# The turned tiles' evacuation moved ahead of the next step's activation, in a feed-forward stage

### What is the reference?

```python
x = L0_attn_x                                   # 2 x 1024 x 256, float32
x = x + _layernorm(_L0_attn_ref(_layernorm(x), ...))   # 16 heads of 128
x = x + _layernorm(_L0_ffn_ref(_layernorm(x), ...))    # the stage of this change
x = x + _layernorm(_L1_attn_ref(_layernorm(x), ...))   # 16 heads of 16, causal
x = x + _layernorm(_L1_ffn_ref(_layernorm(x), ...))    # 16 experts and a shared one
return x

def _L0_ffn_ref(x, gate_w, up_w, down_w, gate_s, up_s, down_s):
    g = jnp.einsum('th,ih->ti', xf, gate_w) * gate_s   # 256 -> 704
    u = jnp.einsum('th,ih->ti', xf, up_w) * up_s
    hdn = jax.nn.silu(g) * u
    out = jnp.einsum('ti,hi->th', hdn, down_w) * down_s
```

### Which lines change?

The copy of a turned group (ScalarE) and its subtraction (VectorE) stood behind the SiLU and the product of the step after the turn. They now stand at the end of the turn's own step, ahead of that SiLU and that product. TensorE's and GpSimd's programs are the same, and so is the order of the banks.

```diff
--- before.py
+++ after.py
@@ -1028,10 +1028,6 @@
                 act.wait_ge(self.first_in, 48)
                 for s in range(STEPS):
                     silu(s)
-                    if s - 1 in X_TURN:
-                        take_hi(before, "x", X_TURN[s - 1])
-                    if s - 1 in NEXT_TURN:
-                        take_hi(after, "next", NEXT_TURN[s - 1])
                     split_hidden(s)
                     if s % 2 == 0 and s // 2 + 1 < N_FFN0:
                         split_hi(s // 2 + 1)
@@ -1039,12 +1035,16 @@
                         before.normalise_acc(act, 3)
                     if s in (X2_ACT, X3_ACT):
                         before.normalise_x(act, 2 + int(s == X3_ACT))
+                    if s in X_TURN:
+                        take_hi(before, "x", X_TURN[s])
                     if s in COPY:
                         copy_out(COPY[s])
                     if s in NEXT_ACC_ACT:
                         after.normalise_acc(act, NEXT_ACC_ACT[s])
                     if s in NEXT_X_ACT:
                         after.normalise_x(act, NEXT_X_ACT[s])
+                    if s in NEXT_TURN:
+                        take_hi(after, "next", NEXT_TURN[s])
                 copy_out(3)
 
             @block.gpsimd
@@ -1099,16 +1099,14 @@
                 before.stats_acc(dve, 3)
                 for s in range(STEPS):
                     product(s)
-                    if s - 1 in X_TURN:
-                        before.take_lo(dve, X_TURN[s - 1], slot(("x", X_TURN[s - 1])))
-                    if s - 1 in NEXT_TURN:
-                        after.take_lo(dve, NEXT_TURN[s - 1], slot(("next", NEXT_TURN[s - 1])))
                     if s % 2 == 0 and s // 2 + 2 < N_FFN0:
                         scale_down(s // 2 + 2)
                     if s in (ACC2_ADD - 1, ACC3_ADD - 1):
                         before.add(dve, 2 + int(s == ACC3_ADD - 1))
                     if s in (ACC2_ADD, ACC3_ADD):
                         before.stats_x(dve, 2 + int(s == ACC3_ADD))
+                    if s in X_TURN:
+                        before.take_lo(dve, X_TURN[s], slot(("x", X_TURN[s])))
                     if s in NEXT_ACC:
                         dve.wait_ge(copied, NEXT_ACC[s] + 1)
                         after.stats_acc(dve, NEXT_ACC[s])
@@ -1116,6 +1114,8 @@
                         after.add(dve, NEXT_ADD[s])
                     if s in NEXT_STATS:
                         after.stats_x(dve, NEXT_STATS[s])
+                    if s in NEXT_TURN:
+                        after.take_lo(dve, NEXT_TURN[s], slot(("next", NEXT_TURN[s])))
```

### Where does the old version spend its time?

The page is one execution under the profiler, slowest core; times in us unless marked ns, Lnnn a source line. Parts: engine busy times, 40 slices in busy tenths (PEclk is TensorE's granted clock), DMA queues, the critical chain, the costliest instruction groups (busy, mean ns, idle before and its releaser), DMA issues. The chain is left out here.

```text
span 2339.7 us, 36944 instructions
## 1 busy us (share of the span) xinstructions
PE 2173.9 (93%) x12840; PEld 1748.8 (75%) x12840; DVE 1509.4 (65%) x2660; ACT 1178.1 (50%) x2137; POOL 540.7 (23%) x543
## 2 busy tenths in 40 slices
PE   4999999999999999999999989778999896999996
PEld 3888888888888888888888878534555454888885
DVE  4776676676666667666766853466565663566665
ACT  3555565565555546545654655346555554333333
POOL 3022031031021020120220134313333333233323
PEclk7999999999999999999999999879998985899998
DMA  2020010010010010100200010100000000000001
GB/s 78 1 39 2 1 39 2 1 39 2 1 39 2 14 27 1 39 2 1 39 28 1 10 44 1 39 1 6 3 3 3 1 1 21 15 21 27 20 20 37
DMA packets 36667, 39.13 MB, mean 17 GB/s; under 512 B 7568, under 2 KB 33040, under 8 KB 36496
## 3 DMA queue, kind: packets, MB, share of 16 engines
q1 hardware_dynamic: 36496, 36.83, 6.0%
HBM read 34.71 MB, written 2.10 MB: 16 GB/s over the span
## 5 line engine op out<-in xcount | busy, mean ns | idle before, releaser
L735 ACT ACTIVATE attn_probT_hi<-psum 128x512 fp32r<-128x512 f32 x512 | 278.3, 595 | 305.5 <-PE psum L621 305.5
L777 DVE TENSOR_REDUCE attn_neg_max<-psum 128x1 f32<-128x1024 f32 x256 | 313.2, 1224 | 179.8 <-PE psum L81 179.1
L823 DVE TENSOR_TENSOR attn_probT_lo<-psum,attn_probT_hi 128x512 fp32r<-128x512 f32 x512 | 327.6, 681 | 38.0 <-ACT attn_probT_hi L735 38.0
L714 ACT ACTIVATE attn_prob<-psum,attn_neg_max 128x1024 f32<-128x1024 f32 x256 | 286.7, 1120 | 7.2 <-DVE attn_neg_max L777 7.2
L621 PE MATMUL psum<-ident_sb,attn_prob 128*128 128x128 f32 x2048 | 267.1, 273 | 20.8 <-ACT attn_prob L714 11.3
L621 PEld LDWEIGHTS psum<-ident_sb,attn_prob 128*128 128x128 f32 x2048 | 237.5, 140 | 61.6 <-DVE attn_probT_lo L823 13.2
L552 POOL TENSOR_TENSOR attn_v_lo<-x_sb,attn_v_hi 128x512 fp32r<-128x512 f32 x64 | 82.0, 1281 | 768.1 <-ACT attn_v_hi L743 768.1
L1809 ACT ACTIVATE attn_probT<-psum 128x512 f32<-128x512 f32 (+3 forms) x384 | 166.8, 488 | 150.4 <-PE psum L1708 146.1
L81 PE MATMUL psum<-attn_probT_hi,attn_v_hi 128*128 128x512 f32 x512 | 212.6, 415 | 0.6 <-DVE attn_probT_lo L823 0.6
L1880 DVE TENSOR_REDUCE attn_peaks<-psum 128x1 f32<-128x512 f32 (+1 forms) x256 | 156.4, 653 | 77.0 <-PE psum L1692 43.2
L81 PE MATMUL psum<-attn_probT_lo,attn_v_hi 128*128 128x512 f32 x512 | 201.6, 394 | 0.0
(11 more groups left out here) (209 smaller groups left out, 4929.6 us busy)
## 6 DMA issues: line engine op xcount, KB each, us to landing
moe_staged<-in_moe_w SPq DMA_DIRECT2D x18, 384.0 KB, 3.0
acc_sb<-in_x SPq DMA_DIRECT2D x4, 512.0 KB, 5.4
x_sb<-in_wq_codes SPq DMA_DIRECT2D x8, 256.0 KB, 2.6
x_sb<-in_wq_scales SPq DMA_DIRECT2D x32, 64.0 KB, 2.9
x_sb<-in_wk_codes SPq DMA_DIRECT2D x8, 256.0 KB, 3.9
x_sb<-in_wk_scales SPq DMA_DIRECT2D x32, 64.0 KB, 4.6
x_sb<-in_wv_codes SPq DMA_DIRECT2D x8, 256.0 KB, 5.1
x_sb<-in_wv_scales SPq DMA_DIRECT2D x32, 64.0 KB, 5.4
```

Of the source, the lines that this page charges most:

```text
L714: nc.scalar.activation(prob[:, i % 2, :], scores(i).rearrange("p a b -> p (a b)"), ACT.Exp, bias=neg_max[:, i % 2:i % 2 + 1], accum_out=to ...
L735: nc.scalar.activation(probT[0][:, g % 2, half_tile * GT:(half_tile + 1) * GT, j * P:(j + 1) * P], ring(use).rearrange("p (t n) -> p t n", ...
L777: nc.vector.tensor_reduce(neg_max[:, i % 2:i % 2 + 1], scores(i), AX.XY, ALU.max, negate=True).then_inc(max_ready, 1)
L823: nc.vector.tensor_tensor(to[1], ring(use).rearrange("p (t n) -> p t n", n=P), f32(to[0]), ALU.subtract).then_inc(ring_free, 1)
```

### How fast was the old version?

| | us |
|---|---|
| median of 3 | 2345.43 |
| lowest, highest | 2341.46, 2352.32 |
| the profiled execution | 2341.46 |
| its span in the profile | 2339.7 |

### What was expected?

In the first feed-forward stage, nearly gapless TensorE was taken to set the path: four new gaps of 3.4 us, less a 0.85 us wait, add 12.8 us to 2345.4 us, giving 2358.2 us, range 2351 to 2368.

### What happened to the run time?

Slower: a run takes 0.76% more time than it did.

The kernel after the change took 2363.03 us (median of 6 runs, 2362.38 to 2370.41), the kernel before 2347.94 us (median of 6, 2337.92 to 2352.45). The ratio is 1.0076, with a 95% interval of 1.0049 to 1.0102: slower by 0.0076 x 2347.9 = 17.8 us, with 11.5 to 24 us as the interval. (The means of the six runs, 2364.4 and 2346.7 us, give that ratio; the medians lie 15.1 us apart.) The two profiled executions have spans of 2339.7 and 2362.6 us, 22.9 us apart.

A forecast was written before the change was run, and what follows sets the result against it.

The forecast's parts named there:

- The chain and the size of the gap: First feed-forward stage, four turns: gate/up projection waits for the product behind copy and subtraction; 3.4 us each, 13.6 us.
- The wait that goes: First feed-forward stage: GpSimd's weight split no longer holds TensorE, as the later projection finds it done; 0.85 us off.
- The clock: Behind the turns: 3.4 us gaps expected too short for a fall; another 3 us per turn would give about 2370 us.
- The sum: Whole kernel: 13.6 - 0.85 = 12.8 us added to 2345.4 us gives 2358.2 us, 0.54% over before.
- The likeliest outcome: Whole kernel: slower, chance 0.61, against 0.36 for the same and 0.03 for faster; the 0.5% bound lay at 2357.2 us.

### Why was the prediction right, and where it fell short?

**What made the kernel slower.** Behind each of the four turns TensorE now stands idle for 3.16 us, in a stage where it had waited for 2.8 us in all. Its next gate/up projection writes the PSUM banks that the product of the step before has still to read, and that product now stands behind the copy and the subtraction of the transposed tile, which can't begin before the transposes end. The projection starts 3.40 us later than before, four times: 13.6 us of the 15.8 us by which the stage grew.

**The chain and the size of the gap: right.** The forecast was that the projection would start 3.4 us late at each turn: counted from where it began before, about 0.3 us until the copy can start, 1.1 us until the subtraction starts behind it, 1.2 us until the product and 0.75 us of product. The trace has 0.34, 1.13, 1.14 and 0.79 us behind step 5, together 3.40 us, and the same 3.40 us at each of the other turns. That it is a chain and not a sum of two moved instructions was shown by the halves: with the copy alone moved the idle was 2.54 us, with the subtraction alone 3.16 us, and with both 3.16 us. That it is TensorE's idle that counts was shown with the transposes put ahead of the down-projection: the same queues on ScalarE and VectorE, 1.72 us of idle per turn instead of 3.16, a stage of 115.7 us instead of 124.8, and 7.5 us over before instead of 17.8.

**The wait that goes: right.** The forecast took 0.85 us off, as the weight split on GpSimd would be done when it is needed. After the change the projection that had waited 0.85 us started without a wait.

**The clock: wrong.** The forecast held gaps of 3.4 us to be too short for the clock to fall, so it left that term at zero. After the change the granted clock fell from 1.00 behind two of the four turns, and the projections there took 4.03 and 4.46 us at partly 1.2 GHz instead of 2.89 us: 1.14 + 1.57 = 2.7 us. With it the stage adds up: 13.6 - 0.85 + 2.7 = 15.5 us, against 15.8 measured. With only the copy moved (2.54 us of idle) it fell behind two of four turns, with only the subtraction moved (3.16 us) behind two of four, and with only the first two turns changed (3.16 us) behind both. It fell behind none with the transposes ahead of the down-projection (1.72 us), and behind none in either trace of the kernel before. The Trainium skill, TensorE: Matmul & The Clock Gate, section "What's actually happening", says that the array's clock is gated by how busy the engine has recently been, down to 1.2 GHz. The traces agree in that the clock fell after gaps: a matmul of 512 columns was recorded with 0.63 us instead of 0.40 us. But with the gaps filled by twelve matmuls of zeros on one row, the records show TensorE busy but for at most 0.2 us, and the clock still fell behind all four turns, with a stage of 130.3 us. So it is shown that the falls came with the changed turns, and what they cost; that TensorE's idle by itself brings them is not shown.

**The sum.** The forecast was 2358.2 us, 12.8 us over before, with the bound of 0.5%, from which a change counts as slower here, just under it. Measured were 2363.0 us, with the kernel before at 2347.9 us over six runs instead of the 2345.4 us of three that the forecast started from. The medians lie 15.1 us apart, and the ratio of 1.0076 makes it 17.8 us (11.5 to 24). The likeliest outcome (slower by over 0.5%) and the range held, though the interval begins just under that bound, at 1.0049; the size was 2 to 5 us short. The falls of the clock, which the forecast left out, cost 2.7 us in the traced stage.

**What stays open.** The stage grew by 15.8 us, the timed runs by 17.8 us, and the profiled execution by 22.9 us. In that execution 1.5 us lie ahead of the stage and are spread, as a second trace of the kernel before had them too. 5.7 us lie in the second attention stage, whose instructions are unchanged and whose TensorE ran longer at a lower granted clock (443.3 to 449.9 us busy). It took 521 us in both traces of before and 525 to 538 us in six traces of changed kernels. Whether a shifted or slowed stage in front makes the clock there fall more often, or this is spread, is not shown: the changed kernels differ among themselves by 13 us there, more than the nearest of them from before (4 us), and the intervals of the timed runs reach some 6 us to either side. With the subtraction alone moved the timed growth, 23.3 us and at least 17.9, was more than the 15.8 us by which its traced stage grew, so more falls of the clock in the stage, or time behind it, must have taken part; which of them is open.

### What carries over to other kernels?

Where a saturated engine writes buffers in turn, ask for each write which reader must be done first, and what stands ahead of that reader in its own queue: work that can't start before the saturated engine finishes something belongs behind that reader, not ahead. Size such a gap as a chain, since moving the later of two dependent instructions already costs all of it (3.16 us of idle with the subtraction alone, 3.16 us with both), and the earlier one most of it (2.54 us). For TensorE add what the clock takes behind a new gap: here gaps of 2.5 to 3.2 us cost up to 1.6 us more each where the clock fell, and gaps of 1.7 us nothing more.

### What did the runs show of the hardware?

- In a stage where TensorE was otherwise busy, the granted clock fell behind two of four idle stretches of 2.54 us and six of ten of 3.16 us, and behind none of four of 1.72 us.
- Matmuls of zeros on one row, issued through the gap, did not hold the clock: it fell behind four turns of four, with TensorE idle for at most 0.2 us before each.
- The same 3035 matmuls of the second attention stage took TensorE from 443.3 to 460.8 us of busy time in executions of kernels that do not differ there, at a mean granted clock of 0.84 to 0.82.
